# Variance of z for groups 2 and 3 from squares on ScalarE, with new instruction orders on four engines

**Profile.** How to read it: one execution, slowest core, us unless ns; L and a number is a source line. 1 busy time by engine, 2 the same in 40 slices (tenths; PEclk the granted TensorE clock), 3 DMA queues, 4 the chain that set the end, 5 groups by cost and what they waited for, 6 DMA issues and landing times.

```text
span 117.0 us, 2052 instructions; the slowest of 8 cores (116.0 to 117.0 us)
## 1 busy us (share of the span) xinstructions
PE 108.6 (93%) x548; PEld 75.6 (65%) x548; DVE 91.1 (78%) x255; ACT 97.5 (83%) x247; POOL 87.9 (75%) x120
## 2 busy tenths in 40 slices
PE   5885999899799999999999999999999999999990
PEld 1464979775565676676767478585657666657860
DVE  4589548999899995898999929997689666579442
ACT  4256879999988799979989987979999889999920
POOL 6188886799689999688895257969944896497970
PEclk9999599999999999999999999999999999999999
DMA  3799993000000000000000020000002000002002
GB/s 49 184 267 289 310 327 125 3 0 0 0 0 0 0 0 0 6 0 3 0 3 0 10 80 6 0 0 0 0 0 90 6 0 3 0 0 90 3 0 90
DMA packets 2891, 5.68 MB, mean 49 GB/s; under 512 B 320, under 2 KB 1216, under 8 KB 2880
## 3 DMA queue, kind: packets, MB, share of 16 engines
q1 hardware_dynamic: 2880, 5.56, 15.5%
HBM read 4.51 MB, written 1.05 MB: 47 GB/s over the span
## 4 chain that ended last, share of the span: by engine, by line
PE 79%; DVE 8%; DMA 3%; ACT 3%; issue 2%; POOLq 1%; SPq 1%; DVEq 0%; ACTq 0%
PE Z L575 6%; PE Y L586 6%; PE Y L592 6%; PE Z L578 6%; PE Z L576 6%; PE Y L587 6%; PE Z L561 6%; PE Z L565 5%; PE Z L562 5%; DMA tok_in<-in_tok_dram 3%; PE F L466 3%; PE Z L447 3%; PE F L494 3%; PE F L489 3%; PE F L477 2%; PE F L473 2%
## 5 line engine op out<-in xcount | busy, mean ns | idle before, releaser
L1077 POOL TENSOR_TENSOR h_lo<-h,h_hi 128x512 fp32r<-128x512 f32 x31 | 39.8, 1293 | 12.9 <-ACT h_hi L743 12.8
L935 DVE TENSOR_TENSOR h<-Z,route 128x512 f32<-128x512 f32 x32 | 21.7, 686 | 5.5 <-ACT Z L737 5.4
L737 ACT ACTIVATE Z<-Z,t_col,s_col 128x512 f32<-128x512 f32 x32 | 23.6, 752 | 0.9 <-PE Z L578 0.7
L926 DVE SCALAR_TENSOR_TENSOR h_lo<-Z,h_hi 128x512 fp32r<-128x512 f32 x32 | 21.3, 683 | 3.0 <-ACT h_hi L731 2.9
L743 ACT ACTIVATE h_hi<-h 128x512 fp32r<-128x512 f32 x32 | 19.9, 636 | 2.8 <-DVE h L935 2.5
L731 ACT ACTIVATE h_hi<-Z 128x512 fp32r<-128x512 f32 x32 | 18.9, 601 | 0.7 <-PE Z L578 0.3
L575 PE MATMUL Z<-h_hi,e_hi 128*128 128x512 f32 x32 | 15.7, 491 | 0.8 <-POOL e_lo L1081 0.8
L586 PE MATMUL Y<-h_hi,eo_hi 128*128 128x512 f32 x32 | 14.0, 437 | 0.0
L592 PE MATMUL Y<-h_lo,eo_hi 128*128 128x512 f32 x32 | 12.8, 399 | 0.0
L578 PE MATMUL Z<-h_lo,e_hi 128*128 128x512 f32 x32 | 12.7, 396 | 0.0
L587 PE MATMUL Y<-h_hi,eo_lo 128*128 128x512 f32 x32 | 12.6, 394 | 0.0
(11 more groups left out here) (180 smaller groups left out, 254.2 us busy)
## 6 DMA issues: line engine op xcount, KB each, us to landing
tok_in<-in_tok_dram SPq DMA_DIRECT2D x3, 384.0 KB, 10.2
xt<-in_xt_dram SPq DMA_DIRECT2D x3, 256.0 KB, 9.9
out_dram<-out_sb SPq DMA_DIRECT2D x3, 256.0 KB, 2.0
e1t<-in_e1t_dram SPq DMA_DIRECT2D x1, 512.0 KB, 7.5
e<-in_e_dram SPq DMA_DIRECT2D x1, 512.0 KB, 9.8
eo<-in_eo_dram SPq DMA_DIRECT2D x1, 512.0 KB, 10.9
tok_in<-in_tok_dram SPq DMA_DIRECT2D x3, 128.0 KB, 3.8
packed<-in_pack_dram SPq DMA_DIRECT2D x1, 297.0 KB, 4.3
```

What stands on the lines that cost most here:

```text
L737: act.activation(Z2[:, i % 2, :], Z2[:, i % 2, :], ACT.Relu, bias=t_col[:, 1, e:e + 1], scale=s_col[:, 1, e:e + 1]).then_inc(s.h2_relu_rea ...
L926: dve.scalar_tensor_tensor(h1_lo[d][:, :], Z1[:, i % 2, :], 0.0, h1_hi[d][:, :].bitcast(F32), ALU.max, ALU.subtract).then_inc(s.h1_lo_read ...
L935: dve.tensor_tensor(by_batch(h2[i % Q_DEPTH]), Z2[:, i % 2, :].rearrange("p (b q) -> p b q", q=C), route[g % 2][:, e, :].unsqueeze(1).broa ...
L1077: pool.tensor_tensor(h2_lo[i % DEPTH][:, :], h2[i % Q_DEPTH][:, :], h2_hi[i % DEPTH][:, :].bitcast(F32), ALU.subtract).then_inc(s.h2_lo_re ...
```

**Old kernel.**

| | before |
|---|---|
| time, median of 3 runs | 118.89 us (118.86 to 119.38) |
| time of the profiled execution | 118.82 us |
| its span, slowest of 8 cores | 117.0 us (116.0 to 117.0) |
| TensorE (PE) busy | 108.6 us, 93% |
| ScalarE (ACT) busy | 97.5 us, 83% |
| VectorE (DVE) busy | 91.1 us, 78% |
| GpSimd (POOL) busy | 87.9 us, 75% |
| chain that ended last | PE 79%, DVE 8%, DMA 3%, ACT 3%, issue 2% |

**Computes.**

```python
# block 1, on layernorm(x):  k = 64 tokens to a chunk
Wh = h @ W
e = leaky(Whc @ a, 0.2)
scores = softmax(blocks * e[..., :, None], axis=-1)
out = einsum('bcij,bcjf->bcif', scores, Whc)
y = leaky(out @ W1 + b1, 0.01)
y = leaky(y @ W2 + b2, 0.01)
z = (y @ W3 + b3) + out
z = (z - mean(z)) / sqrt(var(z) + 1e-5) * ln_g + ln_b
x = x + z
# block 2, on layernorm(x)
w = softmax(mean(x, axis=0) @ Wr + br)
h = relu(bn(einsum('bfd,edh->bfeh', x, W1) + b1))
h = relu(bn(einsum('bfeh,ehk->bfek', h, W2) + b2))
y = einsum('bfeh,ehd->bfed', h, Wo) + bo
x = x + einsum('bfed,fe->bfd', y, w)
```

**Patch.** SQUARES_ON_ACT takes in parts 3 and 4, so that no part is left for stats_z on VectorE. The condition of the one wait in "spread" is written so that it no longer depends on the group's number. All four orders are replaced; cut to the front and to the places named here:

```diff
-SQUARES_ON_ACT = (0, 1, 2)
+SQUARES_ON_ACT = (0, 1, 2, 3, 4)
...
-                    if g == SPREAD_ON_POOL[0]:
+                    if place(g, SPREAD_ON_POOL) == 1:
                         pool.wait_ge(s.mask_ready, 1)
...
 PE_ORDER
-    warm.7 wprep x0_turn.0 x0_turn.1 fdot.0 fdot.1 ends warm.1 turn.0 turn.1 mix.0 mix.1 fdot.2 mlp1.0 mlp1.1 mlp2.0
-    mlp2.1 zmix.0 zmix.1 warm.1 zmlp.0 zmlp.1 fdot.3 turn.2 fdot.4 mix.2 e1_turn.0 e1_turn.1 mlp1.2 zmix.2 x_turn.0
-    x_turn.1 mlp2.2 warm.2 L1.0 L1.1 zmlp.2 router.0 L1.2 L2.0 rw_turn.0 L2.1 y_bias.0 route.0 x1_turn.0 L1.3 L1.4
+    warm.7 x0_turn.0 wprep x0_turn.1 fdot.0 fdot.1 ends turn.0 turn.1 mix.0 mix.1 mlp1.0 fdot.2 mlp1.1 mlp2.0 mlp2.1
+    zmix.0 zmix.1 zmlp.0 zmlp.1 fdot.3 turn.2 fdot.4 mix.2 e1_turn.0 e1_turn.1 mlp1.2 zmix.2 x_turn.0 x_turn.1
+    warm.1 mlp2.2 L1.0 L1.1 router.0 zmlp.2 L1.2 rw_turn.0 L2.0 y_bias.0 L1.3 route.0 x1_turn.0 L2.1 L1.4 turn.3
...
 ACT_ORDER
-    wa_copy xt0.0 xt0.1 leaky.0 leaky.1 exp.0 exp.1 ends e1_abs.0 e1_abs.1 mix.0 mix.1 bn_abs leaky1.0 leaky1.1
-    leaky.2 leaky2.0 leaky2.1 exp.2 square.0 square.1 e1_fold.0 dots e1_fold.1 mix.2 eo_hi.0 e1_hi.0 e1_hi.1 e2_hi.0
-    leaky1.2 xt.0 xt.1 exp.3 leaky2.2 feat.0 feat.1 h1.0 h1.1 e2_hi.1 eo_hi.1 ex.0 square.2 h1.2 rw_t.0 h2_relu.0
+    xt0.0 wa_copy xt0.1 leaky.0 leaky.1 exp.0 exp.1 ends e1_abs.0 mix.0 mix.1 bn_abs e1_abs.1 leaky.2 leaky1.0
+    leaky1.1 leaky2.0 leaky2.1 exp.2 square.0 square.1 e1_fold.0 dots e1_fold.1 mix.2 eo_hi.0 eo_hi.1 e1_hi.0
+    e1_hi.1 leaky1.2 xt.0 xt.1 exp.3 e2_hi.0 h1.0 feat.0 feat.1 leaky2.2 e2_hi.1 h1.1 ex.0 square.2 rw_t.0 h1.2
...
+    feat.2 h1.7 h1.8 h2_hi.5 square.3 ex.1
...
+    feat.3 leaky1.4 h1.16 h1.17 h2_hi.12 leaky2.4 ex.2 h2_relu.13 h2_relu.14 square.4 h2_hi.13 h1.18 h1.19 h2_hi.14
...
 DVE_ORDER
-    steady probs_zero w_centre stats_a.0 stats_a.1 centre weigh.0 weigh.1 mask probs.0 probs.1 pt.0 pt.1 stats_a.2
+    steady centre probs_zero w_centre stats_a.0 stats_a.1 weigh.0 weigh.1 mask probs.0 probs.1 pt.0 pt.1 stats_a.2
...
-    h1_lo.7 logit.1 h2.5 rw.1 h1_lo.8 stats_z.3 gain.3 h1_lo.9 h2.6 h2.7 x1.3 stats_c.3 h1_lo.10 h2.8 probs.4
+    h1_lo.7 logit.1 h1_lo.8 gain.3 rw.1 h2.6 h2.7 h1_lo.9 h1_lo.10 x1.3 stats_c.3 probs.4 h2.8 h1_lo.11 h1_lo.12
...
-    h2.12 h2.13 stats_z.4 h2.14 gain.4 h2.15 h1_lo.17 x1.4 h2.16 stats_c.4 h1_lo.18 h1_lo.19 h1_lo.20 h2.17 h2.18
+    gain.4 h2.14 x1.4 stats_c.4 h1_lo.18 h2.15 h2.16 h2.17 h1_lo.19 h1_lo.20 h2.18 out.1 h1_lo.21 h1_lo.22 x_lo.4
```

More of the change, by code:

```diff
@@ L1099 @@
 PE_ORDER = order("""
-    warm.7 wprep x0_turn.0 x0_turn.1 fdot.0 fdot.1 ends warm.1 turn.0 turn.1 mix.0 mix.1 fdot.2 mlp1.0 mlp1.1 mlp2.0
-    mlp2.1 zmix.0 zmix.1 warm.1 zmlp.0 zmlp.1 fdot.3 turn.2 fdot.4 mix.2 e1_turn.0 e1_turn.1 mlp1.2 zmix.2 x_turn.0
-    x_turn.1 mlp2.2 warm.2 L1.0 L1.1 zmlp.2 router.0 L1.2 L2.0 rw_turn.0 L2.1 y_bias.0 route.0 x1_turn.0 L1.3 L1.4
-    turn.3 L2.2 mix.3 L2.3 L1.5 L1.6 L3.0 mlp1.3 zmix.3 L2.4 x_turn.2 L1.7 L2.5 L1.8 mlp2.3 router.1 L3.1 L1.9
-    zmlp.3 L2.6 L3.2 L3.3 route.1 L2.7 L1.10 L1.11 rw_turn.1 L3.4 L2.8 L3.5 L2.9 y_bias.1 L3.6 L3.7 x1_turn.1 L1.12
@@ new lines @@
+    zmix.0 zmix.1 zmlp.0 zmlp.1 fdot.3 turn.2 fdot.4 mix.2 e1_turn.0 e1_turn.1 mlp1.2 zmix.2 x_turn.0 x_turn.1
+    warm.1 mlp2.2 L1.0 L1.1 router.0 zmlp.2 L1.2 rw_turn.0 L2.0 y_bias.0 L1.3 route.0 x1_turn.0 L2.1 L1.4 turn.3
+    L2.2 L2.3 L1.5 mix.3 L3.0 L2.4 mlp1.3 L1.6 zmix.3 L2.5 x_turn.2 mlp2.3 L1.7 L1.8 zmlp.3 L3.1 router.1 L2.6 L2.7
+    L1.9 L1.10 L3.2 L3.3 L3.4 route.1 L3.5 L3.6 L2.8 L1.11 L3.7 rw_turn.1 L1.12 y_bias.1 L2.9 x1_turn.1 L1.13 L1.14
+    turn.4 L2.10 x_turn.3 mix.4 L2.11 L1.15 L1.16 L3.8 L2.12 L1.17 mlp1.4 L2.13 router.2 mlp2.4 L2.14 zmix.4 zmlp.4
@@ L1110 @@
+    L1.18 L1.19 L2.15 L3.9 L3.10 L3.11 L3.12 route.2 L2.16 L3.13 L1.20 L2.17 L2.18 L3.14 L3.15 L2.19 L1.21 L1.22
+    x_turn.4 L2.20 L1.23 L1.24 L3.16 L3.17 L2.21 rw_turn.2 L2.22 L1.25 router.3 L3.18 y_bias.2 L2.23 L2.24 L3.19
+    L1.26 L1.27 L3.20 route.3 L2.25 L3.21 L3.22 L2.26 L3.23 x1_turn.2 L1.28 rw_turn.3 L2.27 L1.29 L2.28 L1.30 L2.29
+    L1.31 L3.24 L3.25 L2.30 L2.31 y_bias.3 L3.26 L3.27 x1_turn.3 L3.28 L3.29 L3.30 L3.31
 """)
 ACT_ORDER = order("""
-    wa_copy xt0.0 xt0.1 leaky.0 leaky.1 exp.0 exp.1 ends e1_abs.0 e1_abs.1 mix.0 mix.1 bn_abs leaky1.0 leaky1.1
@@ L1113 @@
-    leaky.2 leaky2.0 leaky2.1 exp.2 square.0 square.1 e1_fold.0 dots e1_fold.1 mix.2 eo_hi.0 e1_hi.0 e1_hi.1 e2_hi.0
-    leaky1.2 xt.0 xt.1 exp.3 leaky2.2 feat.0 feat.1 h1.0 h1.1 e2_hi.1 eo_hi.1 ex.0 square.2 h1.2 rw_t.0 h2_relu.0
-    y_bias.0 route.0 x1t.0 h2_hi.0 h2_relu.1 h1.3 h1.4 mix.3 h2_hi.1 h2_relu.2 h2_relu.3 h1.5 h2_hi.2 h1.6 x1n.2
-    leaky1.3 xt.2 h2_relu.4 h1.7 h2_relu.5 feat.2 h2_hi.3 leaky2.3 h1.8 ex.1 h1.9 h2_hi.4 h2_hi.5 h2_relu.6 route.1
-    h2_relu.7 h1.10 rw_t.1 h2_hi.6 exp.4 h2_hi.7 h2_relu.8 y_bias.1 h2_relu.9 h1.11 h2_hi.8 x1t.1 h1.12 x1n.3
@@ L1118 @@
[L1118 to L1122, removed]
@@ L1123 @@
-    h2_hi.26 h2_relu.27 h2_relu.28 h1.30 h2_hi.27 h2_relu.29 h1.31 h2_hi.28 h2_hi.29 rw_t.3 h2_relu.30 h2_relu.31
-    y_bias.3 h2_hi.30 h2_hi.31 x1t.3
+    xt0.0 wa_copy xt0.1 leaky.0 leaky.1 exp.0 exp.1 ends e1_abs.0 mix.0 mix.1 bn_abs e1_abs.1 leaky.2 leaky1.0
+    leaky1.1 leaky2.0 leaky2.1 exp.2 square.0 square.1 e1_fold.0 dots e1_fold.1 mix.2 eo_hi.0 eo_hi.1 e1_hi.0
+    e1_hi.1 leaky1.2 xt.0 xt.1 exp.3 e2_hi.0 h1.0 feat.0 feat.1 leaky2.2 e2_hi.1 h1.1 ex.0 square.2 rw_t.0 h1.2
+    y_bias.0 h2_relu.0 route.0 x1t.0 h2_relu.1 h1.3 h2_hi.0 h2_hi.1 h1.4 h2_relu.2 h2_relu.3 h2_hi.2 mix.3 h1.5
@@ new lines @@
+    h2_relu.4 leaky1.3 h2_hi.3 x1n.2 h1.6 xt.2 leaky2.3 h2_relu.5 h2_hi.4 feat.2 h1.7 h1.8 h2_hi.5 square.3 ex.1
+    h2_relu.6 h2_relu.7 h1.9 h2_hi.6 h1.10 exp.4 h2_hi.7 route.1 h2_relu.8 h1.11 rw_t.1 h1.12 y_bias.1 h2_hi.8
+    h2_relu.9 x1t.1 x1n.3 h1.13 h1.14 xt.3 h2_relu.10 h2_relu.11 h1.15 mix.4 h2_hi.9 h2_hi.10 h2_relu.12 h2_hi.11
+    feat.3 leaky1.4 h1.16 h1.17 h2_hi.12 leaky2.4 ex.2 h2_relu.13 h2_relu.14 square.4 h2_hi.13 h1.18 h1.19 h2_hi.14
+    h2_relu.15 route.2 h2_relu.16 h2_hi.15 h1.20 h2_relu.17 h2_relu.18 x1n.4 h2_hi.16 h1.21 h1.22 xt.4 h2_hi.17
@@ L1125 @@
+    h2_relu.19 h2_relu.20 h2_hi.18 h1.23 h1.24 feat.4 h2_hi.19 h2_relu.21 rw_t.2 h2_relu.22 h2_hi.20 ex.3 h1.25
+    y_bias.2 h2_relu.23 h2_hi.21 h2_hi.22 h2_relu.24 h1.26 h2_hi.23 route.3 h1.27 h2_relu.25 h2_hi.24 h2_relu.26
+    h2_hi.25 x1t.2 h2_hi.26 h1.28 h2_relu.27 h1.29 h2_relu.28 h1.30 rw_t.3 h2_hi.27 h2_relu.29 h1.31 h2_hi.28
+    h2_hi.29 h2_relu.30 h2_relu.31 y_bias.3 h2_hi.30 h2_hi.31 x1t.3
 """)
 DVE_ORDER = order("""
-    steady probs_zero w_centre stats_a.0 stats_a.1 centre weigh.0 weigh.1 mask probs.0 probs.1 pt.0 pt.1 stats_a.2
+    steady centre probs_zero w_centre stats_a.0 stats_a.1 weigh.0 weigh.1 mask probs.0 probs.1 pt.0 pt.1 stats_a.2
@@ L1128 @@
     sums1 b3 weigh.2 unit stats_a.3 probs.2 gain.0 gain.1 pt.2 x1.0 x1.1 stats_c.0 stats_c.1 weigh.3 x1n.0 x1n.1
-    e1_lo.0 e1_lo.1 x_lo.0 x_lo.1 feat.0 feat.1 stats_a.4 h1_lo.0 logit.0 h1_lo.1 rw.0 probs.3 spread.0 gain.2
-    h1_lo.2 h2.0 x1.2 pt.3 h2.1 h1_lo.3 h1_lo.4 stats_c.2 h2.2 weigh.4 h1_lo.5 h1_lo.6 h2.3 x_lo.2 feat.2 h2.4
-    h1_lo.7 logit.1 h2.5 rw.1 h1_lo.8 stats_z.3 gain.3 h1_lo.9 h2.6 h2.7 x1.3 stats_c.3 h1_lo.10 h2.8 probs.4
-    h1_lo.11 h1_lo.12 pt.4 h2.9 h2.10 h1_lo.13 h1_lo.14 x_lo.3 out.0 feat.3 h2.11 logit.2 rw.2 h1_lo.15 h1_lo.16
@@ L1133 @@
-    h2.12 h2.13 stats_z.4 h2.14 gain.4 h2.15 h1_lo.17 x1.4 h2.16 stats_c.4 h1_lo.18 h1_lo.19 h1_lo.20 h2.17 h2.18
-    h1_lo.21 h1_lo.22 x_lo.4 h2.19 out.1 h1_lo.23 h1_lo.24 feat.4 h2.20 h2.21 logit.3 rw.3 h1_lo.25 h2.22 h2.23
-    h2.24 h2.25 h1_lo.26 h1_lo.27 h2.26 h1_lo.28 h1_lo.29 h2.27 out.2 h1_lo.30 h2.28 h2.29 h1_lo.31 h2.30 h2.31
-    h2_lo.31 out.3
+    e1_lo.0 e1_lo.1 x_lo.0 x_lo.1 feat.0 feat.1 stats_a.4 logit.0 h1_lo.0 h1_lo.1 rw.0 probs.3 spread.0 gain.2
+    h1_lo.2 x1.2 h2.0 h2.1 h1_lo.3 pt.3 h1_lo.4 h2.2 stats_c.2 h2.3 weigh.4 h2.4 h1_lo.5 h1_lo.6 x_lo.2 feat.2 h2.5
@@ new lines @@
+    h1_lo.7 logit.1 h1_lo.8 gain.3 rw.1 h2.6 h2.7 h1_lo.9 h1_lo.10 x1.3 stats_c.3 probs.4 h2.8 h1_lo.11 h1_lo.12
+    out.0 pt.4 h2.9 h1_lo.13 h1_lo.14 x_lo.3 h2.10 feat.3 h1_lo.15 h2.11 h2.12 logit.2 h1_lo.16 h1_lo.17 rw.2 h2.13
+    gain.4 h2.14 x1.4 stats_c.4 h1_lo.18 h2.15 h2.16 h2.17 h1_lo.19 h1_lo.20 h2.18 out.1 h1_lo.21 h1_lo.22 x_lo.4
+    h2.19 h2.20 feat.4 h1_lo.23 h1_lo.24 h2.21 h2.22 logit.3 rw.3 h1_lo.25 h2.23 h1_lo.26 h2.24 h2.25 h2.26 h1_lo.27
+    h1_lo.28 h2.27 h1_lo.29 out.2 h1_lo.30 h2.28 h2.29 h1_lo.31 h2.30 h2.31 h2_lo.31 out.3
@@ L1139 @@
     consts rw_zero rstd_a.0 rstd_a.1 bn bn1 e1_sum xb.0 rstd_a.2 size e2_scale.0 scale1 rstd_b.0 rstd_b.1 rstd_a.3
[L1140 to L1143, removed]
+    rstd_c.0 rstd_c.1 bn2 e2_scale.1 e2_lo.0 e2_lo.1 rstd_b.2 xb.1 rstd_a.4 eo_lo.0 eo_lo.1 h2_lo.0 h2_lo.1 rstd_c.2
+    xb.2 residual.0 h2_lo.2 h2_lo.3 h2_lo.4 h2_lo.5 rstd_b.3 spread.1 h2_lo.6 h2_lo.7 rstd_c.3 residual.1 h2_lo.8
```

(2 more changed lines are left out.)

**Effect.** The edit cost 0.72% of the run time.

The kernel got slower by 0.7%: 119.72 us (119.25 to 120.61, 7 runs) against 118.94 us (118.64 to 119.38, 7 runs) for the kernel before in the same series, a ratio of 1.0072 with a 95% interval of 1.0038 to 1.0105. The forecast was 117.9 us, faster. Medians are over all runs of a kernel; a few executions fell into a slower state of the chip, and the ratios leave these out, so that a ratio can differ a little from the quotient of two medians.

A forecast was written before the change was run, and what follows sets the result against it. The prediction took TensorE to bound the kernel from 50 us on, so only the front could move the end. Minus 0.5, minus 0.2 and minus 0.3 summed to minus 1.0 us: 117.9 us, between 117.0 and 119.2.

The forecast's parts named there:

- The squares of groups 2 and 3 lie off the path, ScalarE has idle time for them: worth 0.: From 50 us on: each new square adds about 1.0 us to ScalarE, less than its idle time; worth about 0.
- A microsecond won in front is kept, since the matmuls behind it run without a gap.: Front, where TensorE still waits: time won there reaches the end, as later matmuls run without a gap; total minus 1.0 us.
- Minus 0.5 for one leaky1 hidden behind fdot.2.: Front: mlp2.0 no longer waits about 0.5 us for the first leaky1, which hides behind fdot.2 on TensorE; minus 0.5 us.
- Minus 0.2 for the warming matmuls.: Front: three warming matmuls go; the one at 17.81 us held TensorE about 0.2 us, others partly filled waits; minus 0.2 us.
- Minus 0.3 for the wait for e_lo.: At L2.0: ScalarE's new order removes part of TensorE's 0.81 us wait for e2_lo; counted as minus 0.3 us.
- The clock as the way to the other side, 119.9 us.: Slow clock lasts through mlp2, zmix, zmlp: plus 2.0 less 1.0 us, 119.9; chance of slower by over 0.5%: 0.16.

**Why the prediction was wrong.**

The kernel took 119.72 us where 117.9 was forecast. The main cause of the loss is a collision of two engines off the critical path. With the new orders the last of the four operations x1 = gained * rstd + xb of group 3 on VectorE starts within about 0.01 us of GpSimd's h2_lo.13, a subtraction of 1.3 us. It then takes 1.45 us instead of 0.34, the h1_lo behind it is late, and TensorE starts the expert matmul L1.20 about 0.65 us late. With GpSimd held back until x1 was done, and nothing else changed, the kernel took 119.04 us, a ratio to the kernel before of 1.0005 (0.9967 to 1.0043) in place of 1.0072. From the second MLP layer of group 1 (stage mlp2.2, the last work on TensorE ahead of the experts) to the end of the last matmul it took 87.57 us before, 88.02 after and 87.54 with GpSimd held back, in the mean of 8 cores. Twice a single core of an execution escaped the stall by itself, and was 0.6 to 0.7 us ahead of the seven others.

The Trainium skill, page "SBUF — State Buffer", section "SBUF: two separate sides", says that VectorE and GpSimd share a pair of ports, and that of a GpSimd operation and a VectorE operation with two inputs in SBUF the one that starts first holds it while the other fully blocks. The traces agree on who waits. On the 30 stalled cores of four kernels with this meeting the fourth x1 began from 2 ns ahead of GpSimd's operation to 11 ns behind it, and ended 0.15 us after it; on the two that escaped x1 had begun 6 and 8 ns ahead, took 0.35 us, and GpSimd's took 1.49 and 1.50 us instead of 1.31. The h1_lo stage, which reads one input from PSUM, took 0.68 to 0.69 us beside GpSimd as alone.

Point by point:

- "The squares of groups 2 and 3 lie off the path, ScalarE has idle time for them: worth 0." This step failed, and twice. I compared 1.0 us of work with the idle time in 15 us. Put alone into the old orders, directly ahead of an h2_relu that TensorE needed soon, the squares made the stretch from the first expert matmul to the last 0.5 us longer. In the new orders they earn 0.6 us against bn_stats in the same place, since the reciprocal root gets its input sooner. What they cost hung on what stood right behind them, not on ScalarE's share of idle time.
- "A microsecond won in front is kept, since the matmuls behind it run without a gap." This is the step that carried the whole forecast of minus 1.0 us, and it failed on both sides. In front nothing was won: the first expert matmul did start 0.4 us earlier in the mean (27.31 to 26.89 us), but only because warming matmuls no longer stand between it and mlp2.2 (0.86 us from the start of mlp2.2 to it, before 1.39); mlp2.2 itself started 0.1 us later, at 26.04 us instead of 25.91. What TensorE owes next to the rest, the last matmuls of group 1's z, waits for ScalarE's work on the result of mlp2.2, and so did not come earlier. Behind mlp2.2, 0.45 us were lost, by the stall. A busy time of 15.00 us in 15 us did not exclude it: between the starts of single matmuls in these stretches lie up to 0.4 us more than between others of the same kind, and the wait of 0.65 us stood right behind them, at 80.86 us on core 5. Between the first and the fifth expert matmul (L1.0 to L1.4) TensorE took 0.8 us more than before, as the router and the last matmuls of group 1's z now wait for ScalarE; putting those orders back made this stretch 0.4 us shorter and the kernel no faster, as TensorE then waited 0.58 us for h2 on VectorE.
- "Minus 0.5 for one leaky1 hidden behind fdot.2." The mechanism came as told: on core 0 mlp2.0 started at 15.02 us instead of 15.50. It did not last. On all 8 cores of the changed kernel the softmax weights of group 1 started 2.8 us after GpSimd's xb.0, which on most of them waits for the landing of a transfer, and the fold of e1 started at 19.13 us in the mean against 19.27: 0.15 us were left. With the old front put back the first expert matmul came only 0.1 us later.
- "Minus 0.2 for the warming matmuls." From the fold of e1 to the first expert matmul core 0 took 7.70 us instead of 7.96, about the 0.2 us of one of them. It moved the first expert matmul and not mlp2.2, which started 6.91 us after the fold instead of 6.64, since one warming matmul now stands ahead of it.
- "Minus 0.3 for the wait for e_lo." That wait went, but waits of 0.8 and 0.5 us for the router's input and for rw took its place in the same stretch.
- "The clock as the way to the other side, 119.9 us." The time came near that figure, but the clock was not the main reason, so the nearness is chance. Counted over the runs behind the ratios, 43 of 264 cores had a mean clock under 0.992 in four kernels with the new front; in three with the old front, which has the two single warming matmuls, 20 of 488. Where a trace of these shows the fall, it begins between 10 and 13 us, behind TensorE's waits for the softmax and about that for mix, and is over by 16 us. In the changed kernel a core whose clock fell had a span of 117.9 us in the median, the others 117.1 us. But with the old front put back the ratio stayed at 1.0072, and core 5 of the kernel before, whose clock of 0.86 the forecast started from, had itself such a fall.

So the 1.0 us by which the stretch from the first expert matmul to the last grew is accounted for: 0.54 us are its starting point, which moved without any gain behind it, and 0.45 us are the stall. With GpSimd held back and the orders from L1.0 to L1.4 and of x1.2 and h2.0 put back as well, that stretch was still 0.4 us longer than before, while from mlp2.2 on the kernel was 0.1 us quicker than before. What is left open is small: on the profiled cores the last matmul ended 0.1 us later in the mean with the stall lifted than before (113.57 against 113.48 us), which is less than the cores of one execution differ among themselves.

**What to carry to other kernels.**

When VectorE works on two operands in SBUF, look at what GpSimd runs at that moment, and take the longest operation of a group of equal ones, not its mean: one at four times the time of its fellows points to a collision, which a shift of some hundredths of a microsecond can make or unmake. Whether it costs anything depends on what stands behind it: the kernel before had the same stall one group earlier, and TensorE had no idle time behind it. Idle time summed over a stretch is no slack; slack is the time between an operation's end and the first use of its result, or of the result of whatever stands behind it in the queue. With a TensorE row that reads full, check the starts of the matmuls before counting on it that a gain in front is kept. And measure a gain in front at work that the rest needs: a first matmul that comes earlier because filler ahead of it went is no gain.

**What the runs showed of the hardware.**

- A VectorE operation with both inputs in SBUF (128x128, 0.34 us alone) took 1.38 us (before, x1 of group 2) and 1.45 us (after, x1 of group 3) when a GpSimd operation of 1.3 to 1.4 us started with it or ahead of it. Beside two GpSimd operations (2.61 us together) the four took 3.17 us.
- Both outcomes of a tie occur in one execution of one program, on different cores, and a core is 0.6 to 0.7 us faster or slower by it. VectorE won on the two cores where it had begun 6 and 8 ns ahead, and lost on the 30 where it had begun 2 ns ahead at most.
- TensorE's clock fell on 16% of the cores in four kernels with the new front and on 4% in three with the old one. The two fronts differ in two warming matmuls and in the order of the work; which of the two does it was not tested. The count leaves out the kernel before with the changed orders from L1.0 to L1.4 alone, which has the old front and a wait of 2.2 us that ends at about 39.5 us: there the clock fell on 19 of 32 cores, on the three profiled ones behind that wait.
